# A fused transformer block: attention's first preparation and last outputs in their own banks, experts' rows added in DRAM

## The edit

Attention: the first batch's preparation gets a path of its own: six normalized tiles (in the space of `qk_rest`), transposes in banks 0 to 5, the affine step shared by ScalarE and VectorE, six products of queries and keys in six banks, and the values behind them. The columns of `qkv_w` are laid out so that block t holds the queries and keys of head group t, so a group's reload waits for one block. The large memset of the keys' rows moves behind the values. Behind the last batch, only the job "o21" stays in the old chain; the output products get banks of their own, with copies on ScalarE. In the last steps, where no scores are left, `weigh_values` comes after one more score product. Routing: the residual is also written to a DRAM tensor `total`, each row sent carries the choice's weight in column 193, and both choices of a token carry the same row number. Experts: VectorE also multiplies by the weight, and GpSimd's scatter adds to `total`; each scatter waits for the one before it to land. The phase ends with eight copies from `total` to the output, on two queues; the combine phase is gone.

```diff
@@ attention, @block.sync and @block.gpsimd
-                sp.dma_start(qkv_w[:, :, :], a["qkv_w"].rearrange("(c k) n -> k c n", c=2)).then_inc(w_in, 16)
+                sp.dma_start(aff[:, :, :], a["affine"].rearrange("(c k) t -> k c t", c=2)).then_inc(aff_in, 16)
+                for c in range(2):
+                    for w in range(2):
+                        own = qkv_w[:, c, 0:2 * D].rearrange("k (g w n) -> k g w n", g=NG, w=2)[:, :, w, :]
+                        sp.dma_start(own, a["qkv_w"][c * HALF:(c + 1) * HALF, w * D:(w + 1) * D].rearrange("k (g n) -> k g n", g=NG)).then_inc(w_in, 16)
...
-                parts_out(0, (0, 1))
-                sp.wait_ge(qk_out, 32)
-                load(0)
-                parts_out(0, (2,))
-                sp.wait_ge(qk_out, 48)
+                parts_out(0, 0)
+                sp.wait_ge(qk_out[0], 16)
+                load_queries(0)
+                parts_out(0, 1)
+                parts_out(0, 2)
                 for g in range(1, NG):
+                    sp.wait_ge(qk_out[g], 16)
                     load(g)
...
-                nc.gpsimd.memset(KS[SPLIT:KROWS, :, :], 1.0).then_inc(const_set, 1)
-                pool.wait_ge(const_set, 1)
+                pool.wait_ge(xn_set, TB)
...
-                low_parts(0)
+                pool.wait_ge(l_set, 3)
                 place_values(0, None)
+                pool.wait_ge(v_full, NG)
+                nc.gpsimd.memset(KS[SPLIT:KROWS, :, :], 1.0).then_inc(const_set, 1)
@@ attention, @block.tensor
+                def turn_first(j):
+                    pe.wait_ge(xn_set, j + 1)
+                    for c in range(2):
+                        mm = nc.tensor.transpose(ps[0:HALF, j, c * P:(c + 1) * P], xn0[:, j, c * HALF:(c + 1) * HALF], core.ident[:, :])
+                    mm.then_inc(turned0, 1)
+
+                def queries_keys_first(t, half):
+                    if t == 0:
+                        pe.wait_ge(by_act0, 2 + half)
+                        pe.wait_ge(by_dve0, 1 + 2 * half)
+                    for c in range(2):
+                        mm = nc.tensor.matmul(ps[:, FIRST_BANK[t, half], 0:QH], qkv_w[:, c, t * P:(t + 1) * P],
+                                              hT[:, c, half * QH:(half + 1) * QH], start=(c == 0), stop=(c == 1))
+                    mm.then_inc(made0, 1)
...
-                            if q == 1 and M > 0:
+                            if q == (1 if more else 2) and M > 0:
                                 weigh_values(b, M - 1)
...
-                pe.wait_ge(w_in, 64)
                 pe.sem_inc(pv_done, 3)
-                for j in range(JOBS):
-                    prep_job(0, j, 2)
-                pe.wait_ge(const_set, 4)
+                pe.sem_inc(prep_ready, JOBS)
+                for j in range(TB):
+                    turn_first(j)
+                pe.wait_ge(w_in, 112)
+                for t in range(3):
+                    for half in range(2):
+                        queries_keys_first(t, half)
+                for k in range(TB // 2):
+                    values_first(k)
+                pe.wait_ge(r_set, 7)
                 for t in range(AHEAD):
                     for q in range(GH):
                         scores(0, t, q)
...
-                for what in LATE:
-                    if what == LATE[0]:
-                        job_bank_free(B - 1, "o20")
-                    else:
-                        job_bank_free(B, LATE[LATE.index(what) - 1])
-                    bank6_job(B, what)
+                job_bank_free(B - 1, "o20")
+                bank6_job(B, "o21")
...
+                for j in range(TB + 1):
+                    if j < TB:
+                        for c in range(2):
+                            mm = nc.tensor.transpose(ps[0:HALF, j, c * P:(c + 1) * P], O[:, j, c * HALF:(c + 1) * HALF], core.ident[:, :])
+                        mm.then_inc(out_turned, 1)
+                    if j > 0:
+                        k = j - 1
+                        pe.wait_ge(out_copied, k + 1)
+                        if k > 1:
+                            pe.wait_ge(out_added, k - 1)
+                        nc.tensor.matmul(ps[:, 6 + k % 2, 0:D], oT[0:HALF, k % 2, 0, :], proj_w[0:HALF, 0, :], start=True, stop=False)
+                        nc.tensor.matmul(ps[:, 6 + k % 2, 0:D], oT[:, k % 2, 1, :], proj_w[:, 1, :], start=False, stop=True).then_inc(out_made, 1)
@@ routing, @block.sync and rows_to_send
+                for b in range(B):
+                    sp.wait_ge(hx_set, b + 1)
+                    sp.dma_start(core.total[b * S:(b + 1) * S, :].rearrange("(i p) c -> p i c", p=P),
+                                 core.H[:, b * TB * D:(b + 1) * TB * D].rearrange("p (i c) -> p i c", i=TB)).then_inc(total_out, 16)
...
-                    nc.vector.tensor_copy(send[:, u, :, D], ids[:, bass.ds(n, 1), :].rearrange("p a k -> p (a k)"))
+                    nc.vector.tensor_copy(send[:, u, :, D:D + 2].rearrange("p k a -> p a k"),
+                                          tags[:, :, bass.ds(n, 1), :].rearrange("p a n k -> p a (n k)"))
@@ experts
+                sp.wait_ge(y_out, 16 * NSLOT)
+                for b in range(0, B, 2):
+                    sp.dma_start(core.out[b], total[b]).then_inc(out_done[0], 16)
+                sp.wait_ge(out_done[0], 8 * B)
...
-                with pool.Fori(0, NSLOT // 4) as i:
+                def add_rows(i, u):
+                    pool.wait_ge(y_set, i * 4 + (u + 1))
+                    if not (isinstance(i, int) and u == 0):
+                        pool.wait_ge(y_out, i * 64 + u * 16)
+                    pool.sem_inc(sending, 1)
+                    pool.indirect_dma_start(core.total, bass.IndirectOffsetOnAxis(ap=ys_at[:, u, 0:1], axis=0),
+                                            ys[:, u, :], None, compute_op=ALU.add).then_inc(y_out, 16)
...
+                act.wait_ge(y_out, 16 * NSLOT)
+                for b in range(1, B, 2):
+                    act.dma_start(core.out[b], total[b]).then_inc(out_done[1], 16)
+                act.wait_ge(out_done[1], 8 * B)
...
-                            if has(j, 4):
-                                dve.wait_ge(y_out[w], (s - w) * 4)
-                            bias = core.b2[:, bass.ds(e, 1), :].rearrange("p a n -> p (a n)")
-                            nc.vector.tensor_tensor(ys[:, w, :], ps[:, 5 + t, 0:D], bias, ALU.add).then_inc(sum_set, 1)
-                            nc.vector.tensor_copy(ys_at[:, w, :], xs[:, (2 * (u - 2) + t) % U, D + REST:D + REST + 1]).then_inc(y_set, 1)
+                            slot = (2 * (u - 2) + t) % U
+                            bias = core.b2[:, bass.ds(e, 1), :].rearrange("p a n -> p (a n)")
+                            nc.vector.tensor_tensor(yb[:, t, :], ps[:, 5 + t, 0:D], bias, ALU.add).then_inc(sum_set, 1)
+                            if has(j, 4):
+                                dve.wait_ge(y_out, s * 16 - 48)
+                            nc.vector.tensor_copy(ys_at[:, w, :], xs[:, slot, D + REST:D + REST + 1]).then_inc(part_set, 1)
+                            dve.wait_ge(sum_set, s + 1)
+                            nc.vector.tensor_scalar(ys[:, w, :], yb[:, t, :], xs[:, slot, D + REST + 1:D + REST + 2], None, ALU.mult).then_inc(part_set, 1)
+                            dve.wait_ge(part_set, s * 2 + 2)
+                            dve.sem_inc(y_set, 1)
@@ combine_phase is removed
-PHASES = (embed_phase, project_phase, conv_phase, mix_out_phase, attention_phase, route_phase, expert_phase,
-          combine_phase)
+PHASES = (embed_phase, project_phase, conv_phase, mix_out_phase, attention_phase, route_phase, expert_phase)
```

More of the change, by code:

```diff
@@ L54 @@
 NSLOT = NT * TOPK + E
[L55 removed]
+SLOTW = D + 2
 REST = D - P
@@ L857, in ahead, with load_keys @@
             return (b, M + AHEAD) if M + AHEAD < M_ALL else (b + 1, M + AHEAD - M_ALL)
+        def load_keys(queue, g):
+            row = 0
+            for n in (3, 2, 1):
+                for part in range(n):
+                    src = qk_dram[part, g * P + GH * HD:(g + 1) * P, :].rearrange("(h r) t -> r h t", h=GH)
+                    queue.dma_start(KS[row:row + HD, g * GH:(g + 1) * GH, :], src).then_inc(qk_in[g], 16)
+                    row += HD
         with nc.Block() as block:
@@ L861, in _, with parts_out, load_queries @@
             def _(sp):
-                sp.dma_start(qkv_w[:, :, :], a["qkv_w"].rearrange("(c k) n -> k c n", c=2)).then_inc(w_in, 16)
+                sp.dma_start(aff[:, :, :], a["affine"].rearrange("(c k) t -> k c t", c=2)).then_inc(aff_in, 16)
[3 more added lines that the diff above has]
+                        sp.dma_start(own, a["qkv_w"][c * HALF:(c + 1) * HALF, w * D:(w + 1) * D].rearrange("k (g n) -> k g n", g=NG)).then_inc(w_in, 16)
+                sp.dma_start(qkv_w[:, :, 2 * D:3 * D], a["qkv_w"][:, 2 * D:3 * D].rearrange("(c k) n -> k c n", c=2)).then_inc(w_in, 16)
```

(134 more changed lines are left out.)

113 lines of the change are left out of this document (39 added, 74 removed).

## What the kernel has to compute

```python
h = concat([patch_embedding(x), txt], axis=1)              # 8 x 768 x 192, float32
h = h + gated_long_convolution(layernorm(h))
x = layernorm(h)                                           # B, S, D = 8, 768, 192
# the block that the change touches
qkv = (ln(x, ln1) @ qkv_w).reshape(B, S, 3, 12, 16).transpose(2, 0, 3, 1, 4)
att = softmax(einsum('bhqd,bhkd->bhqk', q, k) * 16 ** -0.5)
o = einsum('bhqk,bhkd->bhqd', att, v).transpose(0, 2, 1, 3).reshape(B, S, D)
x = x + o @ proj_w + proj_b
h2 = ln(x, ln2).reshape(B * S, D)
wts, sel = top_k(h2 @ gate_w + gate_b, 2)                  # 8 experts, 2 for each token
cw = (one_hot(sel, 8) * softmax(wts)[..., None]).sum(axis=1)
res = 0
for e in range(8):
    res = res + cw[:, e:e+1] * (gelu(h2 @ w1[e] + b1[e]) @ w2[e] + b2[e])
out = h + x + res.reshape(B, S, D)
```

## Where the time went without the edit

| | us |
|---|---|
| time, median of 3 | 2087.32 (2085.36 to 2090.57) |
| the profiled execution's own time | 2082.97 |
| its span in the trace | 2081.2 |

### Profiler output for the unedited kernel

One profiled execution on the slowest core, in us unless ns is written; L12 is line 12 of the kernel. 1 busy time (PEld: TensorE's weight loads), 2 busy tenths in 40 slices (PEclk: granted clock), 3 DMA queues, 4 the chain that ended last, 5 costly groups with the idle time before them and its releaser, 6 DMA issues. The chain is left out here.

```text
span 2081.2 us, 38331 instructions
## 1 busy us (share of the span) xinstructions
PE 1722.0 (83%) x12188; PEld 1156.8 (56%) x12189; DVE 1265.6 (61%) x3290; ACT 894.7 (43%) x2334; POOL 372.5 (18%) x327
## 2 busy tenths in 40 slices
PE   4997997459999999999999999644309999999980
PEld 3776886323344444444343434244208999999980
DVE  4576337728888888887878798165633333333326
ACT  0343112124776767676767676422103333333330
POOL 1000111410101010101010100156551222222220
PEclk7998998756999999999999999755559999999995
DMA  3001870032312223222223130034411111111118
GB/s 107 8 0 34 249 218 3 11 69 35 78 28 68 37 58 47 58 47 58 47 58 47 43 62 2 6 86 139 130 60 52 54 53 53 53 51 53 52 36 272
DMA packets 138687, 136.50 MB, mean 66 GB/s; under 512 B 32390, under 2 KB 133138, under 8 KB 138587
## 3 DMA queue, kind: packets, MB, share of 16 engines
q1 hardware_dynamic: 117610, 105.70, 21.5%
q0 software_dynamic: 9984, 20.51, 2.9%
q10 hardware_dynamic: 10992, 9.01, 1.3%
HBM read 94.27 MB, written 40.46 MB: 65 GB/s over the span
## 5 line engine op out<-in xcount | busy, mean ns | idle before, releaser
L1198 DVE TENSOR_REDUCE half_max<-ps 128x1 f32<-128x384 f32 x1152 | 571.4, 550 | 111.8 <-PE ps L1001 101.5
L1001 PE MATMUL ps<-short_then_w 96*128 96x384 bf16 x1152 | 386.6, 338 | 31.4 <-DMA short_then_w<-qk_parts 17.6
L1153 ACT ACTIVATE short_then_w<-ps 128x384 f32<-128x384 f32 x768 | 333.3, 493 | 119.1 <-PE ps L1010 117.3
L1010 PE MATMUL ps<-short_then_w 99*128 99x384 bf16 x1152 | 376.1, 330 | 6.4 <-DMA short_then_w<-minus_max_parts 2.9
L1746 ACT ACTIVATE hiddenT<-ps,x_proj_then_x 128x128 f32<-128x128 f32 x624 | 166.9, 399 | 294.2 <-PE ps L1709 294.2
L1010 PEld LDWEIGHTS ps<-short_then_w 99*128 99x128 bf16 x1152 | 111.0, 97 | 254.0 <-ACT short_then_w L1153 92.1
L1723 PE MATMUL ps<-gate_then_w,hiddenT 128*128 x1248 | 216.5, 330 | 0.0
L1723 PEld LDWEIGHTS ps<-gate_then_w,hiddenT 128*128 128x128 f32 x1248 | 201.4, 190 | 6.2
L1153 ACT ACTIVATE gate_then_w<-ps 128x384 f32<-128x384 f32 x384 | 167.3, 493 | 68.0 <-PE ps L1010 67.0
L1776 DVE TENSOR_TENSOR slot_out<-ps,expert_b 128x192 f32<-128x192 f32 x104 | 37.2, 358 | 249.2 <-PE ps L1723 249.2
L1001 PEld LDWEIGHTS ps<-short_then_w 96*128 96x128 bf16 x1152 | 113.2, 98 | 130.1 <-DVE half_max L1198 55.1
(11 more groups left out here) (197 smaller groups left out, 2405.5 us busy)
## 6 DMA issues: line engine op xcount, KB each, us to landing
short_then_w<-qk_parts SPq DMA_DIRECT2D x288, 96.0 KB, 3.8
toeplitz<-filt_rows SPq DMA_DIRECT2D x48, 512.0 KB, 5.3
qk_parts<-gate_then_w SPq DMA_DIRECT2D x24, 576.0 KB, 3.0
slot_rows<-slot_x SPq DMA_DIRECT2D x104, 96.0 KB, 1.9
expert_rows<-tok_y SPq DMA_DIRECT2D x16, 576.0 KB, 9.5
gate_then_w<-in_w SPq DMA_DIRECT2D x8, 576.0 KB, 6.0
out_dram<-h_resid ACTq DMA_DIRECT2D x8, 576.0 KB, 7.6
slot_rows<-slot_x SPq DMA_DIRECT2D x104, 32.5 KB, 1.8
```

The lines of the kernel that those rows point to most:

```text
L1001: nc.tensor.matmul(ps[:, k % SB, 0:QH], QS[0:SPLIT, g * GH + h, i * P:(i + 1) * P], KS[0:SPLIT, g * GH + h, half * QH:(half + 1) * QH], st ...
L1010: nc.tensor.matmul(ps[:, SB + c % XB, 0:QH], KS[:, g * GH + h, j * P:(j + 1) * P], QS[:, g * GH + h, half * QH:(half + 1) * QH], start=Tru ...
L1153: nc.scalar.activation(PT[M % 3][:, h, :], ps[:, SB + c % XB, 0:QH], ACT.Exp, scale=HD ** -0.5).then_inc(exp_set, 1)
L1198: nc.vector.tensor_reduce(mx[:, g, k // 2, k % 2:k % 2 + 1], ps[:, k % SB, 0:QH], AX.X, ALU.max).then_inc(mx_set, 1)
```

## Measured

New time over old: 0.9688, so faster.

The changed kernel takes 2023.03 us (median of 4, 2021.8 to 2024.89), the one before 2088.72 (median of 4): ratio 0.9688, 95% interval 0.9671 to 0.9705, or 65.7 us less. The prediction was 2032 us, 55 to 57 less. The profiled executions differ by a little less than the medians, 2081.2 and 2020.4 us of span or 60.8, since the one of before is faster than that kernel's timed runs.

A forecast was written before the change was run, and what follows sets the result against it. The prediction took attention's start and end to lie on the path and the experts to be bound by TensorE. Its terms, 25 + 8 + 24 - 2 = 55 us less, led from 2087 to about 2032 us, range 2015 to 2085.

The forecast's parts named there:

- Attention's start, predicted 25 less: From attention's first normalization to its first maximum: a serial chain shortened, the first maximum moving from 463.47 to near 438, 25 us less.
- Attention's end, predicted 8 less: Six output products at TensorE's own pace, with reordered last steps and interleaved statistics: 8 us less.
- its 1.8 us for a product: Attention's output products: about 1.8 us each at TensorE's own pace, in place of about 2.7.
- Routing, predicted 2 more: Routing's write of the residual and the extra column cost VectorE and the queues 2 us.
- The experts, predicted unchanged: Experts stay bound by TensorE, with each adding scatter's wait and landing just hidden.
- The chain: Experts' adding scatters, each waiting for the one before: estimated at 3.5 to 4.2 us each, against about 2.8 for plain ones.
- TensorE's pace: Experts: scatters start every 4.27 us, from 98.2 us over 23 intervals.
- The prediction's way to a slower kernel: Experts: adding scatters of 5.3 us from wait to landing cost 107 us over 104 tiles, about 2139; slower had chance 0.15.
- The end, predicted 24 less: From the last scatter's start to the span's end: 34 us in place of 57.7, 24 us less.
- 9 us to queue and landing: Kernel's end, before the copies: 3 us of landing and 6 us because the last scatters now queue.
- 22 us and 3 of issue and completion: Kernel's end: copying 4.7 MB from DRAM to DRAM takes perhaps 22 us, plus 3 us of issue and completion.

## Review

### Why the prediction was right, and where its terms were off

**The main cause.** The time fell by 65.7 us because three serial stretches, in which the engines mostly waited for each other or for DMAs, became shorter: attention's first preparation by 24.9 us, its last output products with the statistics by 8.5, and the stretch from the last expert's sum to the end by 24.4. The chain of adding scatters, which makes the last of these possible, does not hold TensorE back: the experts take 443.0 us from first to last sum before and after. Put in alone, attention's part took 42.7 us off and the part on routing, experts and output 23.6, together 66.3. The prediction had 33 for attention, 24 for the end and 2 us lost in routing; its sum of 55 was 10.7 short, and attention's 42.7 in place of 33 is most of that. By the traces attention gives 38.4 of it.

**Attention's start, predicted 25 less.** From the last step of the phase ahead to the first maximum the trace shows 62.8 us before and 37.9 after: 24.9. The mechanism was the one named. The first normalization starts 13.0 us after that step before and 9.1 after, as its parameters are now loaded ahead of the large weights: 3.9 us. From there to ScalarE's first read of a product of queries and keys it is 24.4 and 9.1 us, with six banks and the affine step on two engines in place of the hand-over between two banks: 15.3. From there to the first reload it is 15.0 and 8.6, as the reload waits for one block: 6.4. The reload itself takes no less, 10.4 us to the first maximum before and 11.1 after, and it is what ends last now: TensorE waits 7.2 us for it. The runs didn't take these steps one by one. The step that fell short is that the gain was taken to end at the first maximum. 1.2 us more had been won by the first of ScalarE's copies of finished sums, and another 1.7 in the middle of the batches. The waits of TensorE there were 2.3 us for late rows of maxima before and 1.4 after, and 7.5 and 6.5 for ScalarE's copies; why the rows came late is not shown, and single delays of this kind may differ between executions.

**Attention's end, predicted 8 less.** The six output products fell from 16.6 to 9.2 us (1329.60 to 1346.2; 1300.52 to 1309.75), and with the statistics in between them the stretch behind the last sums is 8.5 us shorter. To this come 2.1 us in the last batch, in which the product with the values (`weigh_values`) stands one score product later; ScalarE's waits for score products fell there from 8.5 to 6.0 us. The prediction had counted this order within its 8, so 10.6 stand against 8. TensorE's clock helped without having been reckoned with. Its rows for this stretch, first before, then after in two parts (busy times of PE, PEld, DVE, ACT, POOL; granted clock; DMA share; GB/s):

```profile
1329.60:1346.20 16.60, 11.79 (x36) 8.45 (x36) 4.20 (x12) 0.00 (x0) 0.00 (x0) 0.51 0.00 1
```

```profile
1300.50:1306.50 6.00, 5.94 (x21) 5.14 (x22) 0.98 (x3) 1.52 (x4) 0.00 (x0) 0.50 0.01 3
1306.50:1309.40 2.90, 2.85 (x17) 2.40 (x15) 1.88 (x7) 0.76 (x2) 0.00 (x0) 0.92 0.00 0
```

Before, TensorE was busy for 71% of the stretch and stayed at the lower of its two levels, 1.2 GHz. After, it was busy for 99% of the first 6 us at that level, and then came up to a mean of 0.92: a pair of products takes 0.85 us in the first part and 0.49 in the second. The first sums of the output come 1.7 us apart (1303.31, 1305.01, 1306.72), the last three in 2.7 us together (up to 1309.39) in place of 5.1. So the clock is worth some 2.4 us here, an estimate from these rows, which is nearly the whole of what the prediction was short by at this end; its 1.8 us for a product was right for the lower clock.

**Routing, predicted 2 more.** 1.2 more, up to the experts' first sum. Writing the residual, 4.7 MB, was issued behind GpSimd's additions (from 1337.0, the additions end at 1334.8) and ran beside the gate's products. Which step costs the 1.2 us is not shown.

**The experts, predicted unchanged.** They are, 443.0 us from first to last sum, but the reason given for it, that the chain of scatters is shorter than TensorE's time for a tile, did not hold. The chain was put at 3.5 to 4.2 us; with the additions the scatters start 4.41 us apart in the mean (1549.31 to 1972.30, 96 intervals), of which 3.6 are landing. TensorE's pace was put at 4.27 us in the kernel before, from the first to the last of 24 scatters; but these come in pairs with 1.95 us inside a pair, and 12 gaps of 1.95 and 11 of 6.80 make up its 98.2 us. A pair of tiles takes 8.75 us, so the pace is 4.38:

```profile
1799.30 0.96 POOL L1679 DMA_INDIRECT tok_y<-slot_out,slot_out_at  x1 [5.42 <-DVE slot_out_at L1777]
1801.25 1.21 POOL L1679 DMA_INDIRECT tok_y<-slot_out,slot_out_at  x1 [0.99 <-DVE slot_out_at L1777]
1808.05 0.96 POOL L1679 DMA_INDIRECT tok_y<-slot_out,slot_out_at  x1 [5.60 <-DVE slot_out_at L1777]
```

The chain was thus as long as the pace, and 0.03 us over it. The rows' wait for their scatter grew from 4.1 to 7.0 us over the phase, and TensorE noticed nothing, since the four row buffers leave room for more: with a memset of 1.0 us on GpSimd put ahead of each scatter, TensorE was held back only once that wait had reached 16 us. That the experts stayed unchanged is therefore partly luck.

The prediction's way to a slower kernel was a scatter of 5.3 us from wait to landing, 1 us over TensorE's pace, at a cost of 107 us. As a mechanism it is true, and the condition was not met. With the memset, which made each interval 0.57 us longer, the kernel took 55.7 us more than the changed kernel, near the 59.1 us that 103 intervals give. The kernel's end has no such room as TensorE has: as the scatters run without a pause from about the 23rd on, the last one starts later by whatever is added to each.

The wait for each scatter is what the additions need: in the Trainium skill, DMA: Bandwidth & Descriptors, the section Rules for kernel authors says that an accumulating DMA reads its destination and writes it later, that another write in between is lost, and that one has to wait for the earlier one's semaphore. This case's traces show three times the packets of plain scatters (11703 against 3984 in the same 360 us) and 1.2 us more to landing; whether these are the reads of the destination is not shown. Additions without the wait weren't tried, so no run here shows a lost row.

**The end, predicted 24 less.** 24.4, from the last sum. But this is two misses that cancel, which is luck. The prediction gave 9 us to queue and landing, and from the last multiplication to the copies it is 16.6. The last four tiles come 1.95 us apart and the chain takes 4.3 for each, so it falls behind, and it was 7.0 us behind already (the 98th tile), which the prediction had at nothing. The copies from DRAM to DRAM, put at 22 us and 3 of issue and completion, take 17.5 to the end of the span, 4.7 MB at 270 GB/s over the whole stretch. With scatters that overwrite in place of adding, whose chain is 3.10 us, the kernel is 10.9 us faster, which is the price of adding where nothing covers it.

**What stays open.** Attention's part alone gave 42.7 us less, with 38 to 45 in the interval, and the traces account for 38.4 from the end of the phase ahead of it. The phases ahead, which nothing changed, differ by up to 3.3 us between profiled executions (400.63 to 403.90), so the medians' last 4 us can't be given to a stretch. Single intervals between scatters reach 5.64 us (1972.30 to 1977.94); why is not shown.

### What to carry to other kernels

A serial chain of DMAs costs nothing as long as one link is shorter than the work between two of them, and above that it costs its excess for each link: compare the two intervals before anything else. Take the link from start to start, in the mean and not from the landing alone (4.41 us here for 3.6 of landing), and take the pace over a whole period of the work (8.75 us for two tiles, not 98.2 us over 23 uneven gaps). Buffers between the two hide a small excess from the engine that feeds them, and not from the end of the kernel. Look at the phase's end, as the chain runs on alone there: what it is behind, and what comes in a last burst, is a queue that nothing covers. Preparation ahead of a pipelined loop and output behind it have free banks and idle engines that the loop doesn't have; a path of their own was worth 25 and 8 us here.

### What the runs showed of the hardware

- An indirect scatter of 128 rows of 768 bytes that adds in DRAM takes 1.55 us of GpSimd and 3.6 us to land, a plain one 0.96 and 2.4. The adding one makes three times the packets for the same bytes (11703 against 3984 in 360 us). Each waiting for the one before to land, adding scatters follow each other after 4.41 us in the mean (4.15 to 5.64), and plain ones after 3.10.
- About 0.6 us between a scatter's landing and the start of the next, which looks like idle time of GpSimd in the trace, can be filled with other work of that engine: 1.16 us of memset and gap lengthened the chain by 0.57 for each scatter.
- The granted clock of TensorE rose within attention's last output products once they ran without pauses (0.50 for 6 us at 99% busy, then 0.92), and stayed at 0.51 over 16.6 us at 71% busy in the kernel before.
- Eight copies from DRAM to DRAM on two queues, 590 KB each, took 17.5 us in all with issue and completion.
